# A graph layer on one Trainium2 core: the last turn reordered, and the bias written into h by ScalarE

## The chip, the cores and the metric

The kernel runs on one core of a Trainium2 chip. The metric is the device time of one execution in microseconds (us), the median of several. The granted TensorE clock is given as a share of full speed; 1.0 is 2.4 GHz and 0.5 is 1.2 GHz.

## What is computed

A relational graph convolution with batch norm, a residual and a layer norm over 12,500 nodes of 64 features, 200,000 edges and 64 relations:

```
W = einsum('rb,bio->rio', comp, basis)                  # 64 relation matrices 64x64
msg = x[src] * norm;  seg = etype * N + dst
s = segment_sum(msg, seg)                               # per relation and target
h = relu(einsum('rni,rio->no', s, W) + bias)
res = relu(x @ res_w.T + res_b)
y = h + res;  y = (y - mean(y)) * rsqrt(var(y) + eps) * gamma + beta   # over the nodes
out = layernorm(x + y)                                  # over the 64 features
```

The edges are sorted by target.

## The kernel before

Everything is done by instructions written out by engine; semaphores set the order. h is held transposed in SBUF (`hT`, 64 partitions, a column for each node), and so are x and later y (`xT`).

**Table phase** (to about 665 us). TensorE multiplies 98 tiles of 128 nodes by all 64 relation matrices (L492 to L494); ScalarE and VectorE copy the products from PSUM into a ring of eight units (L677, L848); SP stores them as a table of messages (L338). GpSimd meanwhile gathers the rows of x for 520 edge tiles of 128 edges (the direct tiles, L410, five to a batch, a ring of six batches that lies in `h_arena`), and SP stores these too (L343), on the same queue. In turns 14 to 18 of this phase VectorE writes the bias into five stretches of `hT` (`start_h`, L891), and into the last one (where the ring lay) when all batches are stored.

**Edge phase.** GpSimd gathers one table row for each edge of the other 1043 tiles (L452), 1.25 us for a tile. It is cut into 65 turns of 16 table tiles (four groups, n = 4i + q) and 8 direct tiles. For each group VectorE builds a selection of weights (`selection`, L927, 4 instructions), TensorE sums the rows onto a window of 128 nodes (`sum_group`, L507) and VectorE adds the window to hT (`add_window`, L942). For the direct tiles VectorE builds pair selections (`select_pair`, L949), TensorE sums pairs (`sum_pair`, L530), ScalarE evacuates them (L724), TensorE multiplies all of a turn's by the relation matrices (`transform`, L544, 64 matmuls in two halves) and VectorE adds eight narrow windows (`add_direct`, L963). The transform of turn i runs in turn i + 1.

From turn 25 on, VectorE finishes one chunk of 262 nodes in each turn: y = relu(h) + res (`add_residual`, L969) and its statistics (`chunk_stats`, L975). The low nodes, 0 to 1571, are in four `HEAD` chunks of 394 and 392, and the highest 448 in a last one.

All this lies in an `If` on VectorE, taken where the targets of each tile lie close together; `Else` has slower general ways. The end of the branch before: `last_turn(64)` (L1034), then the direct adds of turn 64, the four `HEAD` chunks, the table sum of the last group (260, three tiles, `narrow_tail`), and the last chunk (L1066 to L1078). Behind the branch the statistics are combined (`bn_aggr`, L1136), the affine map is built, and TensorE, VectorE, ScalarE and GpSimd work through 13 blocks of the output (L637, L1172 to L1190, L752, L468).

The engines' orders in `last_turn` are written out by hand for TensorE (L576) and VectorE (L1034).

Of the kernel before, what the change touches and what calls it, by code (L numbers as in the profile page):

```python
# [33 lines left out]
P = 128  # L34
N_NODES = 12500
N_EDGES = 200000
F = 64
# [5 lines left out]
NODE_TILES = -(-N_NODES // P)  # L43
NODES_PADDED = NODE_TILES * P
ROW = RELS * F
UNIT = 1024
# [32 lines left out]
assert 0 <= GROUPS - FIRST_GROUP - TURNS * QUADS < QUADS  # L79
# [21 lines left out]
CHUNKS = ([(CHUNK_FROM + c * CHUNK, CHUNK) for c in range(CHUNK_TURNS)] + HEAD  # L101
          + [(CHUNK_END, N_NODES - CHUNK_END)])
LAST_DIRECT = (TURNS - 1) * DIRECT_PER_TURN
assert HEAD[-1][0] + HEAD[-1][1] == CHUNK_FROM and 0 < N_NODES - CHUNK_END <= BANK
# [12 lines left out]
def gnn_program(nc, x_rows, x2T, src_cols, type_cols, dst_cols, dst_flat, weight_cols, basis2, compT,  # L117
# [5 lines left out]
    with ctx:  # L123
# [73 lines left out]
        order = h_arena[0:1, UNIT:UNIT + ORDERED + CHUNK_TURNS + DIRECT_TILES + DIRECT_PER_TURN]  # L197
# [65 lines left out]
        h_zeroed = sem("h_zeroed")  # L263
# [8 lines left out]
        window_summed = sem("window_summed")  # L272
        sum_free = sem("sum_free")
# [198 lines left out]
        def _(pe):  # L472
# [27 lines left out]
            def sum_group(q, turn, rhs, width, ready, free, tiles=GROUP, last_rows=P):  # L500
# [8 lines left out]
                last.then_inc(window_summed, 1)  # L509
# [49 lines left out]
            with pe.If((group_span < WINDOW) & (direct_span < NARROW)):  # L559
# [16 lines left out]
                def last_turn(i):  # L576
                    pe.wait_ge(res_free, i)
                    for q in range(QUADS):
                        n = QUADS * i + q
                        if q == QUADS - 1:  # L580
                            transform(i, 0)
                            transform(i, 1)
                        sum_group(q, i, narrow(q), WINDOW, n + 1, n + 1)
                        if q < 2:
                            transform(i - 1, q)
                        if q < QUADS - 1:
                            sum_pair(n, i, q)
                        if q == QUADS - 2:
                            sum_pair(n + 1, i, q + 1)
                        if q == 1:  # L590
                            pe.wait_ge(sum_free, QUADS * i + QUADS + 1)
                            res_chunk(i)
                    pe.wait_ge(res_free, RES_CHUNKS + 1)
                    for n in range(TURNS * QUADS, GROUPS - FIRST_GROUP):
                        sum_group(n % QUADS, n // QUADS, narrow(n % QUADS), WINDOW, n + 1, n + 1,
                                  **tail(FIRST_GROUP + n))
# [643 lines left out]
```

## Time and profile before

| | us |
|---|---|
| median of 3 runs (2021.05 to 2021.83) | 2021.13 |
| the profiled execution | 2022.79 |
| its span in the profile | 2021.0 |
| GpSimd busy | 1495.9 (74%) |
| TensorE matmuls busy | 1542.5 (76%) |
| VectorE busy | 1308.4 (65%) |
| ScalarE busy | 400.7 (20%) |

The page gives shares of the whole span; what a change is worth is read from the stretch in which it lies. A timeline row gives the start, the length, the engine, line and tile, and in brackets the idle time of the engine just before, with what ended it. A row of "x8" merges eight instructions that follow each other. Times are counted from the span's start.

### The profile page before, as it was taken

The page shows a single profiled execution, that of the slowest core. Times are in us where ns is not written, and L with a number is a line of the kernel's source. Part 1 is how long each engine was busy: PE and PEld are TensorE (multiplying, and loading weights), DVE is VectorE, ACT ScalarE, POOL GpSimd, SP SyncE. Part 2 cuts the span into 40 slices and gives each one's busy share as a digit, 9 for nine tenths or more (in the row PEclk, how much of TensorE's full clock was granted, in tenths as well). Part 3 has the DMA queues.
Part 4 walks back from the last instruction along what each step waited for, and adds up shares of the span by engine and source line. Part 5 has one row for each costly group of instructions (what it writes and reads, how often), then busy time and mean ns, then how long its engine had stood idle before and what let it go on. Part 6 is the DMA issues. An engine that isn't in the chain of part 4 may idle for free.

```text
span 2021.0 us, 39408 instructions
## 1 busy us (share of the span) xinstructions
PE 1542.5 (76%) x11215; PEld 994.8 (49%) x11264; DVE 1308.4 (65%) x3225; ACT 400.7 (20%) x560; POOL 1495.9 (74%) x1581
## 2 busy tenths in 40 slices
PE   4897999989985477777777777777777777776775
PEld 2332433333332355656565555565555656555655
DVE  5766766656653566666666666667666666767666
ACT  3333333333332011111111111111111111111112
POOL 7777777777777777777777777777777777777771
PEclk8999999999998789888888889888988898888887
DMA  9999999999999211111111111111111111111111
GB/s 333 357 399 395 394 398 399 397 396 398 386 389 362 47 39 40 39 41 38 41 39 39 39 39 40 39 41 38 41 39 40 38 41 39 40 39 41 39 34 65
DMA packets 163357, 308.10 MB, mean 152 GB/s; under 512 B 38532, under 2 KB 85579, under 8 KB 162989
## 3 DMA queue, kind: packets, MB, share of 16 engines
q1 hardware_dynamic: 111969, 255.67, 32.6%
q0 software_dynamic: 50016, 51.30, 12.5%
q10 hardware_dynamic: 1338, 0.79, 0.1%
q14 instruction: 26, 0.21, 0.0%
q8 instruction: 8, 0.13, 0.0%
HBM read 81.84 MB, written 225.77 MB: 152 GB/s over the span
## 4 chain that ended last, share of the span: by engine, by line
POOL 57%; issue 26%; PE 5%; SPq 5%; DMA 3%; DVE 3%; ACT 0%; POOLq 0%; DVEq 0%
POOL gathered_rows L452 41%; POOL h_arena L410 15%; SPq L338 4%; DMA message_table<-y_stage 1%; PE psum L544 1%; SPq L343 1%; PE psum L637 1%; DMA gathered_rows<-message_table,row_index 1%; DMA row_index<-src_cols 1%; PE psum L492 1%; PE psum L493 1%; PE psum L494 1%; PE psum L507 1%; PE psum L530 0%; DVE y_stage L848 0%
## 5 line engine op out<-in xcount | busy, mean ns | idle before, releaser
L452 POOL DMA_INDIRECT gathered_rows<-message_table,row_index x1043 | 985.0, 944 | 317.8 <-issue 315.4
L507 PE MATMUL psum<-y_stage,gathered_rows 128*64 128x128 f32 x2086 | 418.8, 310 | 366.1 <-DMA gathered_rows<-message_table,row_index 326.6
L410 POOL DMA_INDIRECT h_arena<-x_rows,direct_src x520 | 502.1, 966 | 158.8 <-issue 156.4
L507 PEld LDWEIGHTS psum<-y_stage,gathered_rows 128*64 128x64 f32 x2086 | 242.0, 148 | 565.5 <-DMA gathered_rows<-message_table,row_index 467.4
L949 DVE TENSOR_SCALAR y_stage<-psum,direct_key,weight 128x512 f32<-128x512 f32 x520 | 403.7, 799 | 8.6 <-issue 5.8
L724 ACT COPY y_stage<-psum 128x512 f32<-128x512 f32 x260 | 152.2, 585 | 1153.3 <-PE psum L544 638.3
L848 DVE COPY y_stage<-psum 128x1024 f32<-128x1024 f32 x196 | 239.7, 1224 | 193.7 <-DMA message_table<-y_stage 135.8
L927 DVE TENSOR_SCALAR y_stage<-psum,dst_key,weight 128x128 f32<-128x128 f32 x1044 | 353.0, 395 | 0.5 <-DVE psum L921 0.5
L530 PE MATMUL psum<-y_stage 128*64 128x256 f32 x2080 | 347.7, 428 | 1.6 <-DVE y_stage L949 1.6
L544 PE MATMUL psum<-y_stage,w_pairs 128*64 128x64 f32 x4160 | 320.8, 248 | 0.7 <-ACT y_stage L724 0.7
L493 PE MATMUL psum<-w_mid,x_hm 128*128 128x512 bf16 x784 | 299.6, 382 | 28.1 <-DVE x_hl L830 14.4
L544 PEld LDWEIGHTS psum<-y_stage,w_pairs 128*64 128x64 f32 x4160 | 319.2, 163 | 1.5 <-ACT y_stage L724 1.5
L492 PE MATMUL psum<-w_lowhigh,x_hl 128*128 128x512 bf16 x735 | 281.2, 383 | 49.2 <-DVE y_stage L848 19.6
L494 PE MATMUL psum<-w_high,x_hm 128*128 128x512 bf16 x784 | 299.4, 382 | 0.0
L677 ACT COPY y_stage<-psum 128x1024 f32<-128x1024 f32 x196 | 198.2, 1012 | 404.2 <-DMA message_table<-y_stage 311.0
L942 DVE TENSOR_TENSOR h_arena<-h_arena,psum 64x128 f32 x261 | 72.9, 279 | 293.5 <-PE psum L507 284.4
L530 PEld LDWEIGHTS psum<-y_stage 128*64 128x64 f32 x2080 | 203.7, 151 | 11.8 <-DVE y_stage L949 2.5
L492 PEld LDWEIGHTS psum<-w_lowhigh,x_hl 128*128 128x128 bf16 x784 | 76.3, 97 | 245.4 <-issue 125.0
L963 DVE TENSOR_TENSOR h_arena<-h_arena,psum 64x8 f32 x520 | 76.7, 147 | 111.4 <-PE psum L544 100.3
L494 PEld LDWEIGHTS psum<-w_high,x_hm 128*128 128x128 bf16 x784 | 76.9, 98 | 94.6 <-issue 3.3
L493 PEld LDWEIGHTS psum<-w_mid,x_hm 128*128 128x128 bf16 x784 | 76.8, 98 | 64.1 <-issue 2.2
L825 DVE TENSOR_TENSOR x_rem<-xT,x_hl 64x128 f32<-64x128 bf16 (+1 forms) x98 | 29.6, 303 | 13.3 <-DVE x_hl L823 0.6
(86 smaller groups left out, 399.8 us busy)
## 6 DMA issues: line engine op xcount, KB each, us to landing
message_table<-y_stage SPq DMA_DIRECT2D x392, 512.0 KB, 5.9
gathered_rows<-message_table,row_index POOLq DMA_INDIRECT x1043, 2.4
x_direct<-h_arena SPq DMA_DIRECT2D x104, 160.0 KB, 5.6
y_stage<-x_direct SPq DMA_DIRECT2D x260, 64.0 KB, 1.9
h_arena<-x_rows,direct_src POOLq DMA_INDIRECT x520
xT<-x2T SPq DMA_DIRECT2D x1, 6144.0 KB, 29.9
out<-y_stage SPq DMA_DIRECT2D x12, 256.0 KB, 2.0
h_arena<-basis SPq DMA_DIRECT2D x1, 2048.0 KB, 8.3
```

The source lines that it names most:

```text
L410: pool.indirect_dma_start(out=direct_rows[:, s, k, :], out_offset=None, in_=x_rows, in_offset=bass.IndirectOffsetOnAxis(ap=direct_src[:, t ...
L452: pool.indirect_dma_start(out=gathered_rows[0:rows, slot, :], out_offset=None, in_=table, in_offset=bass.IndirectOffsetOnAxis(ap=row_index ...
L492: nc.tensor.matmul(psum[:, at], x_hl[:, t, :], w_lowhigh[:, at], start=True, stop=False)
L493: nc.tensor.matmul(psum[:, at], x_hm[:, t, :], w_mid[:, at], start=False, stop=False)
L494: last = nc.tensor.matmul(psum[:, at], x_hm[:, t, :], w_high[:, at], start=False, stop=True)
L507: last = nc.tensor.matmul(psum[0:F, q * BANK:q * BANK + width], gathered_rows[0:rows, slot, :], rhs(k, rows), start=(k == 0), stop=(k == t ...
L530: last = nc.tensor.matmul(psum[parity * F:(parity + 1) * F, bank + j * half:bank + (j + 1) * half], direct_x[:, q, j * F:(j + 1) * F], pai ...
L544: last = nc.tensor.matmul(psum[0:F, 6 * BANK:6 * BANK + DIRECT_PER_TURN * NARROW], w_pairs[:, r, :], pair_sums[:, r, :], start=(r == 0), s ...
L677: nc.scalar.copy(stage(t, u), unit_psum(u)).then_inc(act_free, 1)
L848: nc.vector.tensor_copy(stage(t, u), unit_psum(u)).then_inc(dve_free, 1)
L927: last = nc.vector.tensor_scalar(select[:, s, k, :].rearrange("p (n r t) -> p n r t", r=REL_PAIRS, t=2), node_bank, dst_key[:, bass.ds(t, ...
L949: last = nc.vector.tensor_scalar(pair_select[:, q % 2, j, :], key_bank, direct_key[:, bass.ds(t, 1)], weight[:, bass.ds(t, 1)], ALU.is_equ ...
```

## The change

Four things change.

1. The bias is written into `hT` by ScalarE (`begin_h`) and no longer by VectorE, at the same turns of the table phase; the piece where the ring lay is ScalarE's too, and VectorE waits for `h_begun` in its branch.
2. The first three `HEAD` chunks are finished on VectorE in turns 61, 62 and 63, which are written out and no longer part of a loop. The check that the data allow this has three small key instructions in place of one. The chunks' numbers follow.
3. The last turn has a new order on TensorE and VectorE: transform 63 and the direct sums stand ahead of the second group, transform 64 ahead of the fourth; the direct adds of turn 64 and the fourth `HEAD` chunk come before the last window of the turn.
4. The sum of group 260 has a semaphore of its own (`last_summed`), and its window is added behind VectorE's branch, then the last chunk's residual and statistics.

```diff
-CHUNKS = ([(CHUNK_FROM + c * CHUNK, CHUNK) for c in range(CHUNK_TURNS)] + HEAD
-          + [(CHUNK_END, N_NODES - CHUNK_END)])
+HEAD_TURN = TURNS - len(HEAD)
+CHUNKS = [(CHUNK_FROM + c * CHUNK, CHUNK) for c in range(HEAD_TURN - CHUNK_TURN)]
+for h in range(len(HEAD)):
+    CHUNKS += [(CHUNK_FROM + (HEAD_TURN - CHUNK_TURN + h) * CHUNK, CHUNK), HEAD[h]]
+CHUNKS.append((CHUNK_END, N_NODES - CHUNK_END))
...
                 def last_turn(i):
                     pe.wait_ge(res_free, i)
...
+                    n = QUADS * i
+                    sum_group(0, i, narrow(0), WINDOW, n + 1, n + 1)
+                    transform(i - 1, 0)
+                    transform(i - 1, 1)
+                    sum_pair(n, i, 0)
+                    sum_pair(n + 1, i, 1)
+                    sum_group(1, i, narrow(1), WINDOW, n + 2, n + 2)
+                    pe.wait_ge(sum_free, n + QUADS + 1)
+                    res_chunk(i)
+                    sum_pair(n + 2, i, 2)
+                    sum_pair(n + 3, i, 3)
+                    sum_group(2, i, narrow(2), WINDOW, n + 3, n + 3)
+                    transform(i, 0)
+                    transform(i, 1)
+                    sum_group(3, i, narrow(3), WINDOW, n + 4, n + 4)
                     pe.wait_ge(res_free, RES_CHUNKS + 1)
...
+                    sum_group(0, i + 1, narrow(0), WINDOW, n + 5, n + 5, summed=last_summed, **tail(GROUPS - 1))
...
-            with act.Fori(LOAD_TURN, NODE_TILES // 2) as i:
+            with act.Fori(LOAD_TURN, ZERO_TURN) as i:
                 evacuate(i)
+
+            def begin_h(first, end):
+                nc.scalar.copy(hT[:, first:end], cols[:, 0:1].broadcast_to([F, end - first])).then_inc(h_begun, 1)
+
+            act.wait_ge(flag_ready, 1)
+            act.wait_ge(w_copied, 4)
+            act.wait_ge(w_parts, UNITS)
+            act.wait_ge(s_cols, 64)
+            for z in range(RING_AT // ZERO_COLUMNS):
+                begin_h(z * ZERO_COLUMNS, (z + 1) * ZERO_COLUMNS)
+                with act.Fori(ZERO_TURN + z, ZERO_TURN + z + 1) as i:
+                    evacuate(i)
+            begin_h(ROWS_AT, H_COLUMNS)
+            with act.Fori(ZERO_TURN + RING_AT // ZERO_COLUMNS, NODE_TILES // 2) as i:
+                evacuate(i)
+
+            for s in range(RING):
+                act.wait_ge(direct_stored[s], 16 * len(range(s, BATCHES, RING)))
+            begin_h(RING_AT, ROWS_AT)
...
-            for z in range(RING_AT // ZERO_COLUMNS):
-                start_h(z * ZERO_COLUMNS, (z + 1) * ZERO_COLUMNS)
-                with dve.Fori(ZERO_TURN + z, ZERO_TURN + z + 1) as i:
-                    table_turn(i)
-            start_h(ROWS_AT, H_COLUMNS)
...
+                        if head is not None and q == 1:
+                            add_residual(chunk + 1, *HEAD[head])
+                        if head is not None and q == 2:
+                            chunk_stats(chunk + 1, *HEAD[head])
...
+                    dve.wait_ge(sum_free, n + QUADS)
+                    pair(0)
+                    pair(1)
+                    starts = load_bases(base_row, g, QUADS)
+                    selection(g + 1, 1)
+                    window(0)
+
+                    direct_bases = load_bases(direct_base_row, LAST_DIRECT - DIRECT_PER_TURN, DIRECT_PER_TURN)
+                    pair(2)
+                    dve.wait_ge(sum_free, n + QUADS + 1)
+                    for j in range(DIRECT_PER_TURN):
+                        add_direct(i - 1, j, direct_bases[j])
+                    pair(3)
+                    selection(g + 2, 0)
+                    window(1)
+
+                    selection(g + 3, 1)
+                    dve.wait_ge(res_free, i)
+                    add_residual(chunk, at, CHUNK)
+                    window(2)
+
+                    selection(g + 4, 0)
+                    chunk_stats(chunk, at, CHUNK)
+                    last_bases = load_bases(direct_base_row, LAST_DIRECT, DIRECT_PER_TURN)
+                    dve.wait_ge(sum_free, n + QUADS + 3)
+                    for j in range(DIRECT_PER_TURN):
+                        add_direct(i, j, last_bases[j])
+                    dve.wait_ge(res_free, RES_CHUNKS + 1)
+                    add_residual(chunk + 1, *HEAD[-1])
+                    window(3)
+                    chunk_stats(chunk + 1, *HEAD[-1])
+                    dve.wait_ge(sum_free, n + QUADS + 4)
...
-                with dve.Fori(CHUNK_TURN, TURNS - 1) as i:
+                with dve.Fori(CHUNK_TURN, HEAD_TURN) as i:
                     both(i, finish=True)
+                for h in range(len(HEAD) - 1):
+                    both(HEAD_TURN + h, finish=True, head=h)
                 last_turn(TURNS - 1)
...
-                for c in range(CHUNK_TURNS, len(CHUNKS) - 1):
-                    add_residual(c, *CHUNKS[c])
-                    if c > CHUNK_TURNS:
-                        chunk_stats(c - 1, *CHUNKS[c - 1])
-                chunk_stats(len(CHUNKS) - 2, *CHUNKS[-2])
-                narrow_tail(FIRST_GROUP, TURNS)
-                add_residual(len(CHUNKS) - 1, *CHUNKS[-1])
-                chunk_stats(len(CHUNKS) - 1, *CHUNKS[-1])
...
+            last_base = load_bases(base_row, GROUPS - 1, 1)[0]
+            dve.wait_ge(last_summed, 1)
+            last_window = hT[:, bass.ds(last_base, WINDOW)]
+            nc.vector.tensor_tensor(last_window, last_window, psum[0:F, 0:WINDOW], ALU.add).then_inc(last_added, 1)
+            dve.wait_ge(last_added, 1)
+            add_residual(LAST_CHUNK, *CHUNKS[-1])
+            chunk_stats(LAST_CHUNK, *CHUNKS[-1])
```

## Rows read from the trace of the kernel before

**Rows 1.** The page, part 4: the chain that ended last, by engine.

```profile
POOL 57%; issue 26%; PE 5%; SPq 5%; DMA 3%; DVE 3%; ACT 0%; POOLq 0%; DVEq 0%
```

**Rows 2.** The page, part 5: the group of the table gathers.

```profile
L452 POOL DMA_INDIRECT gathered_rows<-message_table,row_index x1043 | 985.0, 944 | 317.8 <-issue 315.4
```

**Rows 3.** Timeline of GpSimd, five gathers of the row of 1563.

```profile
49.02 0.94 POOL L410 DMA_INDIRECT h_arena<-x_rows,direct_src  x1 [0.30 <-issue]
...
216.53 1.72 POOL L410 DMA_INDIRECT h_arena<-x_rows,direct_src  x1 [0.30 <-issue]
...
236.66 1.61 POOL L410 DMA_INDIRECT h_arena<-x_rows,direct_src  x1 [0.30 <-issue]
...
1946.13 1.03 POOL L452 DMA_INDIRECT gathered_rows<-message_table,row_index  x1 [0.30 <-issue]
...
1966.20 0.90 POOL L452 DMA_INDIRECT gathered_rows<-message_table,row_index  x1 [0.30 <-issue]
```

**Rows 4.** Timeline of TensorE in the last turn.

```profile
1950.40 2.94 PE L544 MATMUL psum<-y_stage,w_pairs 128*64 128x64 f32 x31
...
1955.15 1.97 PE L544 MATMUL psum<-y_stage,w_pairs 128*64 128x64 f32 x31
...
1961.65 1.08 PE L530 MATMUL psum<-y_stage 128*64 128x256 f32 x8 [1.25 <-DVE y_stage L949]
...
1965.75 5.67 PE L544 MATMUL psum<-y_stage,w_pairs 128*64 128x64 f32 x64 [0.69 <-ACT y_stage L724]
1971.26 1.83 PE L507 MATMUL psum<-y_stage,gathered_rows 128*64 128x128 f32 x14
```

**Rows 5.** Timeline of VectorE, a copy in the table phase, then the last turn.

```profile
216.21 1.22 DVE L891 COPY h_arena<-cols 64x2048 f32<-64x2048 f32 x1
...
1945.60 0.28 DVE L942 TENSOR_TENSOR h_arena<-h_arena,psum 64x128 f32 x1 [1.27 <-PE psum L507]
1945.91 0.42 DVE L969 SCALAR_TENSOR_TENSOR xT<-h_arena,xT 64x262 f32<-64x262 f32 x1
...
1960.07 2.97 DVE L949 TENSOR_SCALAR y_stage<-psum,direct_key,weight 128x512 f32<-128x512 f32 x4 [0.16 <-DVE h_arena L963]
1962.95 1.35 DVE L927 TENSOR_SCALAR y_stage<-psum,dst_key,weight 128x128 f32<-128x128 f32 x4
...
1973.27 2.16 DVE L963 TENSOR_TENSOR h_arena<-h_arena,psum 64x8 f32 x8 [0.56 <-DVE h_arena L942]
...
1977.03 0.54 DVE L969 SCALAR_TENSOR_TENSOR xT<-h_arena,xT 64x392 f32<-64x392 f32 x1
...
1979.39 0.26 DVE L942 TENSOR_TENSOR h_arena<-h_arena,psum 64x128 f32 x1
...
1980.34 0.62 DVE L975 BATCH_NORM_STATS2 w_lowhigh<-xT 64x6 f32<-64x448 f32 x1
1983.16 1.36 DVE L1136 BATCH_NORM_AGGREGATE mv<-w_lowhigh 64x2 f32<-64x270 f32 x1 [2.20 <-issue]
```

**Rows 6.** The instructions of line L891.

```profile
L891 DVE COPY h_arena<-cols x6: 1152/1220/1553, 216.2 to 667.6; 64x2048 f32<-64x2048 f32 x4, 64x2688 f32<-64x2688 f32 x1, 64x1920 f32<-64x1920 f32 x1
```

**Rows 7.** Busy time by engine in six stretches around these copies: their sum.

```profile
sum 11.55, PE 9.38 PEld 3.99 DVE 10.45 ACT 4.03 POOL 10.57; mean PE 1.56 PEld 0.67 DVE 1.74 ACT 0.67 POOL 1.76
```

**Rows 8.** Timeline of ScalarE, a copy within SBUF.

```profile
48.17 1.90 ACT L682 COPY w_pairs<-h_arena 64x2048 f32<-64x2048 f32 x1
```

**Rows 9.** Timeline of SP's queue, the store of direct batch 30.

```profile
218.64 0.94 SPq L343 DMA_DIRECT2D x_direct<-h_arena  x1
```

**Rows 10.** DMA issues from 200 to 300 us: count, size, median us to landing.

```profile
x_direct<-h_arena SPq DMA_DIRECT2D x17, 160.0 KB, 5.7
```

**Rows 11.** DMA share in tenths, 640 to 665 us in 40 equal slices.

```profile
DMA  9999999998999999999740272020302063302020
```

**Rows 12.** The chain in order of time: from a gather's start to its landing.

```profile
1957.46 2.47 DMA gathered_rows<-message_table,row_index
```

**Rows 13.** A stretch of the last turn: busy times, granted clock, DMA share, GB/s.

```profile
1962.50:1969.50 7.00, 5.96 (x47) 4.51 (x44) 3.27 (x10) 2.45 (x3) 3.69 (x4) 0.52 0.11 23
```

More of the change, by code:

```diff
@@ L196, in gnn_program @@
         ORDERED = GROUPS - 1 - FIRST_GROUP
-        order = h_arena[0:1, UNIT:UNIT + ORDERED + CHUNK_TURNS + DIRECT_TILES + DIRECT_PER_TURN]
+        order = h_arena[0:1, UNIT:UNIT + ORDERED + CHUNK_TURNS + DIRECT_TILES + DIRECT_TILES - HEAD_DIRECT]
         order_max = sb("order_max", [1, 1], f32)
@@ L272, in gnn_program @@
         window_summed = sem("window_summed")
+        last_summed = sem("last_summed")
+        last_added = sem("last_added")
         sum_free = sem("sum_free")
@@ L498, in _, with sum_group @@
             pe.wait_ge(dve_free, 2 * NODE_TILES + 2)
-            def sum_group(q, turn, rhs, width, ready, free, tiles=GROUP, last_rows=P):
+            def sum_group(q, turn, rhs, width, ready, free, tiles=GROUP, last_rows=P, summed=window_summed):
                 pe.wait_ge(select_ready, ready)
@@ L508, in sum_group @@
                                             rhs(k, rows), start=(k == 0), stop=(k == tiles - 1))
-                last.then_inc(window_summed, 1)
+                last.then_inc(summed, 1)
             def tail(g):
@@ L888, in _ @@
                 table_turn(i)
-            def start_h(first, end):
-                nc.vector.tensor_copy(hT[:, first:end], cols[:, 0:1].broadcast_to([F, end - first])
-                                      ).then_inc(h_zeroed, 1)
-            dve.wait_ge(w_copied, 4)
-            dve.wait_ge(s_cols, 64)
-            for z in range(RING_AT // ZERO_COLUMNS):
-                start_h(z * ZERO_COLUMNS, (z + 1) * ZERO_COLUMNS)
-                with dve.Fori(ZERO_TURN + z, ZERO_TURN + z + 1) as i:
-                    table_turn(i)
-            start_h(ROWS_AT, H_COLUMNS)
-            with dve.Fori(ZERO_TURN + RING_AT // ZERO_COLUMNS, NODE_TILES // 2 - 1) as i:
+            with dve.Fori(ZERO_TURN, NODE_TILES // 2 - 1) as i:
                 table_turn(i)
             table_turn(NODE_TILES // 2 - 1, last=True)
-            for s in range(RING):
-                dve.wait_ge(direct_stored[s], 16 * len(range(s, BATCHES, RING)))
-            start_h(RING_AT, ROWS_AT)
             table_stored(dve)
@@ L986, in _, with both @@
             with dve.If((group_span < WINDOW) & (direct_span < NARROW)):
-                dve.wait_ge(h_zeroed, RING_AT // ZERO_COLUMNS + 2)
+                dve.wait_ge(h_begun, RING_AT // ZERO_COLUMNS + 2)
                 dve.sem_inc(turns_added, 1)
                 selection(FIRST_GROUP, 0)
-                def both(i, finish=False):
+                def both(i, finish=False, head=None):
                     first = isinstance(i, int) and i == 0
@@ L999, in both @@
                         adds = q >= 2 and not first
[L1000 removed]
+                        at = CHUNK_FROM + (i - CHUNK_TURN) * CHUNK
+                        chunk = i - CHUNK_TURN + (head or 0)
                         if finish and q == 0:
@@ new lines, in last_turn, with pair, window @@
+                    n = QUADS * i
+                    g = FIRST_GROUP + n
+                    chunk, at = LAST_CHUNK - 2, CHUNK_END - CHUNK
+                    def pair(q):
+                        for j in range(PAIR):
+                            select_pair(n + q, q, j)
+                    def window(q):
+                        dve.wait_ge(window_summed, n + q + 1)
+                        add_window(n + q, q, starts[q])
+                    dve.wait_ge(sum_free, n + QUADS)
+                    pair(0)
```

76 lines of the change are left out of this document (19 added, 57 removed).

## The prediction

> **What bounds the kernel now.** I read four views in this order: the chain that ended last, the groups of instructions, GpSimd's timeline, and then every engine's timeline over the last 80 us. The chain gives GpSimd 57% and "issue" 26% [rows 1]: that is one indirect gather of 944 ns after another with 0.30 us between them [rows 2, 3]. A gather costs 1.25 us, there are 520 + 1043, and none waits for anything. So GpSimd sets the end until its last gather ends at 1966.20 + 0.90 = 1967.10. Behind that lies a tail in which the other engines finish: TensorE's last transform and sums until 1973.09, VectorE's adds and four low chunks until 1980.96, a gap of 2.20 us called "issue", and the aggregate of the statistics at 1983.16 [rows 4, 5]. From there to the end is 37.8 us that the change doesn't touch. Only two things can pay: a shorter row of gathers, or an earlier aggregate. I work in span time: 2021.0 in the profiled execution, whose own time is 2022.79, 1.66 above the median of 2021.13.
>
> **Part 1: ScalarE writes the bias into h.** Six VectorE copies at L891 go [rows 6]. They look free, since VectorE has idle time; the gathers beside them say otherwise. In the six stretches around them GpSimd's six gathers are busy 10.57 us, against 6 x 0.944 = 5.66 [rows 7]: the copies cost 4.9 us of the row that sets the end. One pair: copy 216.21 to 217.43, gather 216.53 to 218.25 [rows 3, 5], so this gather ended 0.82 us after the copy did. The write moves to ScalarE. Nearest row: its copy of the same 64x2048 f32, SBUF to SBUF, takes 1.90 us, and the gather at 49.02, wholly beside it, keeps 0.94 [rows 3, 8]. So I take the whole 4.9 as gain. Bounds: 4.9 if ScalarE disturbs nothing; nothing if it disturbs as VectorE did.
>
> ScalarE pays 4 x 1.90, and by width 2.5 and 1.8 for the other two. In the table phase its evacuations come late by up to 1.9 us at five places, some 10 us if the store stream never made it up. Queued behind are TensorE's units, SP's table stores and, on the same queue, the direct stores that free the gathers' ring. Cover: batch 36's first gather, at 236.66, needs the store of batch 30, issued at 218.64 [rows 3, 9], landed by about 225.3 (5.7 us, the median of such stores there [rows 10]): 11 us spare. At the end the DMA engines leave full load at about 652.5 [rows 11], while the first table gather starts near 664.6; five of the six gains make that 660.5. Eight us spare against at most 10 in the worst sum: 2 us if that cover fails, and I cost it at nothing. VectorE's first selection waits for ScalarE's last piece instead of its own, and comes some 1 us earlier; the sum it feeds has over 10 us before GpSimd needs its slot.
>
> **Part 2: low chunks move into turns 61 to 63.** Each of these turns gets one residual (0.54 us) and one statistics instruction (under 0.62 us) on VectorE [rows 5]. Queued behind them are a turn's selections, and TensorE waits for those. Nothing late follows: in turn 63 VectorE still idles 1.27 us before its last window, waiting for TensorE [rows 5], more than the two together cost. The three extra key instructions before (0.15 us each) cost nothing for the same reason. The three turns are no longer a loop; its back jump (0.46 us of VectorE idle) goes too, beside other work.
>
> The new residuals now run beside gathers. A row warns: the residual 1945.91 to 1946.33 had started when the gather of 1946.13 began, and that gather took 1.03 instead of 0.94, again ending 0.83 after the VectorE instruction [rows 3, 5]. Of 1042 table gathers but the one near 667 it is the only one over 0.96 us, beside 40 such residuals: the others fell elsewhere in a gather. Three residuals of 0.55 us can each cost between 0 and 0.55 - 0.12 = 0.43 us, 1.3 at most; by chance of position about 0.2. I take 0.2. Part 1 and this: GpSimd ends 4.7 us earlier. The Trainium skill (SBUF — State Buffer, section Who interferes with whom) has this as a rule: a VectorE instruction with two SBUF inputs contends with a GpSimd instruction that reads SBUF, and whichever issues first holds the shared ports for the whole instruction. By it each residual could hold a gather for its whole length, 1.65 us for three (0.3 more than my worst); the row at 1946.13 agrees that it happens, and the other residuals show that it is seldom.
>
> **Part 3: the last turn.** I rebuild it in the old execution's time, leaving out the 4.7. Anchors: group 256 is summed by 1950.6, where TensorE's transform 63 begins [rows 4]; gathers land 2.47 us after they start [rows 12], the last one at 1968.7.
> TensorE: both halves of transform 63 next (64 matmuls, the first 31 in 2.94 as before, the rest at 0.064, as the next 31 in 1.97) to 1955.3; direct sums 256 and 257, 8 matmuls in 1.08 each, to 1957.4 [rows 4]. VectorE had finished its first two pair selections by 1948.9 and the window at 1951.0; it now idles until direct sum 256 frees the buffer at 1956.3. Then: pair 258 1.5, eight direct adds 2.2, pair 259 1.5, selection 1.35 [rows 5], to 1963.1. That is the new wait: TensorE's third group stands behind this selection. TensorE: group 258 to about 1964.2, then transform 64, before 1965.75. At 0.064 a matmul it would end at 1968.2; but the granted clock was 0.52 over 1962.5 to 1969.5, which is mostly the lower level of 1.2 GHz [rows 13], and the old transform took 5.67 of the same 64. The new one follows idle of a like size (1.8 us before the last direct sum), so I take a slow start: end 1969.5, bounds 1968.2 and 1970.1. Groups 259 and 260 follow, 1.83 [rows 4]: the last sum is there at 1971.3.
> VectorE: transform done 1969.5; eight adds 2.2, one residual, window, to T = 1972.6. There the branch ends. Before, it was left when the last residual was done, at 1980.31, and the aggregate started 2.85 later, of which 2.20 shows as the gap [rows 5]. I take 2.85 for the jump and 0.35, an estimate from the 0.56 us before the eight adds at 1973.27, for reading the base: the last window's add starts at 1975.8, well after its sum. Then add 0.28, residual 0.62, statistics 0.62, with 0.1 between: the aggregate starts at 1977.4 against 1983.16. Gain 5.8; bounds 5.1 (transform at 1970.1) and 7.1 (1968.2). Of the old tail what has gone is 3.8 us of low chunks less one, and some 1.9 of TensorE; what comes back is that add, residual and statistics stand behind the jump and no longer before it. TensorE's and ScalarE's own jumps have over 6 us before the aggregate is done.
> The Trainium skill (Runtime: NRT & Kernel Launch, section Instruction fetch mechanics) says of such a jump that a taken branch to code outside the window already fetched waits for a DMA. The trace agrees as far as one gap can.
>
> **Sum.** 4.9 - 0.2 + 5.8 = 10.5. The profiled execution: 2022.79 - 10.5 = 2012.3; median 2021.13 - 10.5 = 2010.6. The last 37.8 us stay: its matmuls start at half clock after idle before and after.
>
> **Rivals.** *(a) The jump is hidden or cheap*: TensorE is still summing, or the target is near. For: the page's gap is one instance. Against: VectorE leaves at 1972.6, after the last sum. It gives back 2.8: 2007.8.
> *(b) ScalarE's writes hold the gathers as VectorE's did.* For: it is the same write into the same rows. Against: the gathers beside its 1.90 us copy. It takes 4.9 away: 2015.5.
> *(c) The residuals in turns 61 to 63 hold gathers, each at its worst*: the rule above as a mechanism of this kernel. For: the 1.03 us gather. Against: one in 40. 1.1 more: 2011.7.
> *(d) The last turn is later than rebuilt*, by a further stall between pair 259, its evacuation and the transform, or by reading bases after the jump (the code there is new). 3 us: 2013.6.
> *(e) Slower: straight-line code starves VectorE.* Turns 61 to 63 and the last are four long stretches without a loop; if every some hundred instructions cost the 2.2 us of the jump, that is lost in turns 61 to 64. Idle time of 5 us a turn takes up about two such stalls; it decides from the point where more than 10.5 us stay over at the last turn, about nine stalls: 2025 or more. Against: the old last turn, straight-line too, shows no such gap [rows 5].
> *(f) Little happens*: (b) and (d) together, or something of the table phase comes late by more than its 8 us: about 2018.5.
>
> **Chances.** Forecast 0.62, own range 2008.5 to 2013.0; (a) 0.12, (b) 0.08, (c) 0.05, (d) 0.06, (e) 0.03, (f) 0.04. The range leaves out (e), (f) and some of the far side of (a) and (b): 2007.2 to 2015.6. A measurement of this kernel tells some 0.2%, 4.0 us, from no change: everything below 2017.1 is faster, which is all but (e) and (f).
>
> **What would show it.** Right: no gather over 1.1 us between 210 and 270 and near 667 but ScalarE copies of 1.9 us there; the last gather 4.7 us earlier, at 1962.4; the last transform starting about 1.6 us earlier relative to the last gather; one gap of 2.2 to 3 us before the last window's add; the aggregate at 1972.7 in the new span. Wrong: lengthened gathers beside ScalarE's copies, gaps called "issue" on VectorE within turns 61 to 64, GpSimd waiting for SP's stores near 660, or a last sum later than VectorE's return from the branch.

## The result, and the profile after

The changed kernel takes 2012.73 us (median of 5, 2012.42 to 2014.48), the kernel before 2021.26 beside it (median of 5, 2021.05 to 2023.39): ratio 0.9958, interval 0.9944 to 0.9972. On a second chip the same two gave 2013.36 against 2022.40, ratio 0.9951 (0.9938 to 0.9965). So it is 8.5 to 9.9 us faster, where 10.5 was forecast. In the profiled executions the span went from 2021.0 to 2010.9, by 10.1.

The page of the changed kernel, the chain and the group of direct gathers, beside [rows 1]:

```profile
POOL 52%; issue 25%; SPq 12%; PE 4%; DVE 3%; DMA 2%; ACT 0%; DVEq 0%; POOLq 0%; ACTq 0%
...
L417 POOL DMA_INDIRECT h_arena<-x_rows,direct_src x520 | 497.9, 958 | 158.8 <-issue 153.0
```

GpSimd is still what sets the end, and a gather in itself costs what it did: the 1043 table gathers have a mean of 944 ns, as in [rows 2]. The 520 direct gathers took 502.1 us before and take 497.9 now: 4.2 us, which is the five copies of the table phase.

ScalarE's timeline, its first copy:

```profile
214.24 1.90 ACT L710 COPY h_arena<-cols 64x2048 f32<-64x2048 f32 x1
```

GpSimd's timeline beside the first, in turn 61, and its last gather:

```profile
215.13 0.94 POOL L417 DMA_INDIRECT h_arena<-x_rows,direct_src  x1 [0.30 <-issue]
...
1886.23 1.15 POOL L459 DMA_INDIRECT gathered_rows<-message_table,row_index  x1 [0.30 <-issue]
...
1961.34 0.90 POOL L459 DMA_INDIRECT gathered_rows<-message_table,row_index  x1 [0.30 <-issue]
```

A gather wholly inside ScalarE's 1.90 us copy keeps 0.94, where it was 1.72 beside VectorE's [rows 3]. Beside the six copies no gather takes over 0.95. The gather of 1886.23 is the price of part 2 in this execution: it met a new residual that ran from 1886.02 to 1886.57, and ended 0.81 us behind it. The last gather ends at 1962.24 instead of 1967.10: 4.86 us.

TensorE's timeline of the last turn, to be read beside [rows 4]:

```profile
1945.59 5.08 PE L551 MATMUL psum<-y_stage,w_pairs 128*64 128x64 f32 x63
...
1956.99 1.08 PE L537 MATMUL psum<-y_stage 128*64 128x256 f32 x8 [2.46 <-DVE y_stage L964]
...
1959.77 4.90 PE L551 MATMUL psum<-y_stage,w_pairs 128*64 128x64 f32 x64
1964.51 1.83 PE L514 MATMUL psum<-y_stage,gathered_rows 128*64 128x128 f32 x14
```

And VectorE's, beside [rows 5]:

```profile
1951.65 1.53 DVE L964 TENSOR_SCALAR y_stage<-psum,direct_key,weight 128x512 f32<-128x512 f32 x2 [5.44 <-PE psum L537]
...
1955.40 1.53 DVE L964 TENSOR_SCALAR y_stage<-psum,direct_key,weight 128x512 f32<-128x512 f32 x2 [0.16 <-DVE h_arena L978]
...
1964.88 1.01 DVE L978 TENSOR_TENSOR h_arena<-h_arena,psum 64x8 f32 x4 [2.86 <-PE psum L551]
1966.38 1.01 DVE L978 TENSOR_TENSOR h_arena<-h_arena,psum 64x8 f32 x4 [0.49 <-DVE h_arena L978]
...
1968.03 0.27 DVE L957 TENSOR_TENSOR h_arena<-h_arena,psum 64x128 f32 x1
...
1971.62 0.28 DVE L1169 TENSOR_TENSOR h_arena<-h_arena,psum 64x128 f32 x1 [2.84 <-issue]
...
1973.25 1.37 DVE L1175 BATCH_NORM_AGGREGATE mv<-w_lowhigh 64x2 f32<-64x270 f32 x1
```

The gap called "issue" has moved: it now stands before the last window's add. TensorE had that sum ready at 1966.34 and the add ran at 1971.62. From the last gather's end to the aggregate it was 16.1 us and is 11.0, so the tail gave 5.05. With 4.86 of gathers and 0.2 behind the aggregate that is the 10.1 of the spans. Two new waits stand in these rows: VectorE idles 5.44 us for the first direct sum, and TensorE 2.46 us for VectorE's selection of pair 259, which stands behind eight direct adds (1953.10 to 1955.25).

### The profile page after: what moved, and what is told of

The parts are those of the page before. It is cut to its first block, busy times and chain, and to the rows that moved or that the text cites. A ratio compares the mean times of both kernels' runs of the same rounds, so it can differ in the third digit from the quotient of the medians.

```text
span 2010.9 us, 39356 instructions
## 1 busy us (share of the span) xinstructions
PE 1549.5 (77%) x11264; PEld 993.6 (49%) x11264; DVE 1299.6 (65%) x3221; ACT 411.8 (20%) x566; POOL 1491.0 (74%) x1581
## 4 chain that ended last, share of the span: by engine, by line
POOL 52%; issue 25%; SPq 12%; PE 4%; DVE 3%; DMA 2%; ACT 0%; DVEq 0%; POOLq 0%; ACTq 0%
POOL gathered_rows L459 41%; POOL h_arena L417 10%; SPq L345 9%; SPq L350 3%; PE psum L551 1%; PE psum L642 1%; DMA row_index<-src_cols 1%; DMA gathered_rows<-message_table,row_index 1%; PE psum L514 1%; DMA x_direct<-h_arena 0%; PE psum L499 0%; DMA message_table<-y_stage 0%; PE psum L537 0%; PE psum L500 0%; PE psum L501 0%
## 5 line engine op out<-in xcount | busy, mean ns | idle before, releaser
L417 POOL DMA_INDIRECT h_arena<-x_rows,direct_src x520 | 497.9, 958 | 158.8 <-issue 153.0
L964 DVE TENSOR_SCALAR y_stage<-psum,direct_key,weight 128x512 f32<-128x512 f32 x520 | 403.8, 799 | 16.4 <-PE psum L537 8.9
L499 PE MATMUL psum<-w_lowhigh,x_hl 128*128 128x512 bf16 x784 | 299.8, 382 | 65.6 <-DVE x_hl L854 28.8
```

Of the source, the lines that this page charges most:

```text
L417: pool.indirect_dma_start(out=direct_rows[:, s, k, :], out_offset=None, in_=x_rows, in_offset=bass.IndirectOffsetOnAxis(ap=direct_src[:, t ...
L499: nc.tensor.matmul(psum[:, at], x_hl[:, t, :], w_lowhigh[:, at], start=True, stop=False)
L964: last = nc.vector.tensor_scalar(pair_select[:, q % 2, j, :], key_bank, direct_key[:, bass.ds(t, 1)], weight[:, bass.ds(t, 1)], ALU.is_equ ...
```

## The experiments

The changed kernel, twice, and eleven further ones ran on five chips; every ratio is to the kernel before, taken beside it. The chips differ: before's medians were 2021.26, 2027.08, 2022.40, 2022.83 and 2021.40.

### Part 1 alone, and all but part 1

`bias_only` is the kernel before with this part of the diff alone:

```diff
-                nc.vector.tensor_copy(hT[:, first:end], cols[:, 0:1].broadcast_to([F, end - first])
-                                      ).then_inc(h_zeroed, 1)
...
+                nc.scalar.copy(hT[:, first:end], cols[:, 0:1].broadcast_to([F, end - first])).then_inc(h_begun, 1)
```

> The kernel before, with ScalarE writing the bias into h and nothing else changed. Theory: VectorE's six copies held up six gathers by 4.9 us in all, and GpSimd's row of gathers sets the end. So no gather beside ScalarE's copies is over 1.1 us, the last gather ends near 1962.2 instead of 1967.1, the tail behind it is as long as before (16.1 us to the aggregate), and the time falls by 4.9 us (span near 2016.1). Rival: ScalarE's writes hold gathers up too, or its lateness comes back through the store stream: then the last gather ends near 1967 and the time stays within 1 us of before.

2020.95 against 2027.08: ratio 0.9973 (0.9964 to 0.9982), 5.5 us faster. No gather beside a copy is lengthened. The absolute numbers expected missed: in this execution most gathers take 0.947 us and not 0.944, and over 1563 of them that is up to 4.7 us, so the last one ended at 1967.89. What speaks is the ratio and the gathers beside the copies. The tail behind the last gather missed too: it is 13.4 us and not 16.1, of which more below. The rival of less than 1 us falls.

`bias_back` is the changed kernel with the opposite edit.

> The changed kernel, with the bias written by VectorE again; the last turn and the low chunks stay as changed. Theory: the two parts add up, so this is 4.9 us slower than the changed kernel (span near 2015.8) and 5 us faster than before; the last gather ends near 1967. Rival: the new last turn is set by something other than the last gathers, and the earlier gathers were no use to it: then it is within 1 us of the changed kernel.

2020.91 on the same chip: ratio 0.9972 (0.9962 to 0.9982), 5.7 us faster than before. The changed kernel didn't run on this chip; `add_inside`, described below, is close to it and was 5.1 us faster there (2015.85), where 4.9 was expected. In its profiled execution, `bias_back`'s last gather ends at 1968.90, and gathers of 1.57, 1.56, 1.72, 1.71, 2.12 and 1.49 us are back beside the copies. The other parts are worth about 5.7 us without part 1, which is what two parts that add up give.

The cause of part 1 doesn't rest on the times alone. From 205 to 270 us and near 667 the gathers take 5.0, 4.7 and 4.6 us more than their usual length in the three traces in which VectorE copies (before, `bias_back`, `heads_only`), and 0.2 to 0.4 in the eleven others.

### What it is in the copy

`bias_memset` is the kernel before; VectorE writes the same columns at the same places, but reads nothing. The bias is left out of the result.

```diff
-                nc.vector.tensor_copy(hT[:, first:end], cols[:, 0:1].broadcast_to([F, end - first])
+                nc.vector.memset(hT[:, first:end], 0.0
                                       ).then_inc(h_zeroed, 1)
```

> The kernel before, with VectorE still writing all of h's start at the same six places, but as a memset to zero, which reads nothing (so the bias is left out of the result). Theory: what held the gathers up was the copy's use of the ports that VectorE shares with GpSimd (it reads and writes SBUF at two elements a cycle, 2048 columns in 1.22 us), not a write of this size from VectorE: the memset takes 2.1 us or more, no gather beside it is over 1.1 us, and the time falls by 4 to 5 us as with ScalarE. Rival: any VectorE write into this array holds gathers up while it lasts; then, at 2.1 us each, the six gathers lose more than before, some 8 us, and the kernel is 3 us slower than before.

2017.92 against 2022.83: ratio 0.9975 (0.9966 to 0.9985), 5.0 us faster. The instructions of its line, and GpSimd's timeline inside the first of them, which starts at 217.45:

```profile
L891 DVE MEMSET h_arena<- x6: 1658/1765/2298, 217.4 to 665.0; 64x2048 f32 x4, 64x2688 f32 x1, 64x1920 f32 x1
```

```profile
217.86 0.94 POOL L410 DMA_INDIRECT h_arena<-x_rows,direct_src  x1 [0.30 <-issue]
```

The memset takes 1.76 us, 0.5 longer than the copy (2.1 was expected), and holds nothing up. So it is not that VectorE writes there, nor for how long. What is left is what the copy has and the memset hasn't: it reads SBUF, and it does 2048 columns in 1.22 us and not 1.76. No run here separates these two. This agrees with the Trainium skill (SBUF — State Buffer, section Who interferes with whom), by which a VectorE instruction with at most one SBUF input, outside its two-port modes, doesn't contend with GpSimd, while a copy can enter such a mode.

### What a residual beside gathers costs

Both kernels are the changed one with 144 further instructions in turns 25 to 60, whose result isn't used:

```diff
+                        if finish and head is None:
+                            nc.vector.scalar_tensor_tensor(
+                                out=h_arena[F:P, 1024 + 400 * q:1418 + 400 * q], in0=h_arena[F:P, 0:394], scalar=0.0,
+                                in1=h_arena[F:P, 4096:4096 + 394], op0=ALU.max, op1=ALU.add).then_inc(extra, 1)
```

`crowd_psum` has `in1=psum[F:P, 7 * BANK:7 * BANK + 394]`.

> The changed kernel with one more instruction of a residual's form and width (394 columns, two SBUF inputs, result not used) ahead of each of the four groups in turns 25 to 60: 144 more. Theory: such an instruction holds a gather up when the gather starts while it runs, until 0.83 us after its end, 0 to 0.4 us more than 0.94; a gather starts every 1.25 us and the instruction is 0.55 long, so 20 to 70 gathers between 1160 and 1880 us are over 1.0 us and the last gather ends 3 to 12 us later than in the changed kernel. Rival: the two or three lengthened gathers in turns 61 to 63 have another cause (code fetched for the written-out turns), and here none is.

> The same 144 instructions with their second input read from PSUM instead of SBUF. Theory: one SBUF input doesn't touch what GpSimd needs: no gather between 1160 and 1880 us is over 1.0 us, and the last gather ends where it does in the changed kernel. Rival: it is VectorE's load or its writes that lengthen gathers: then as many as with two SBUF inputs.

With two SBUF inputs 69 gathers of those turns are over 1.0 us, 17.1 us more than 0.944 each in all, and the last gather ends at 1981.07; with one of them in PSUM none is, and it ends at 1964.66. The times, of one execution each, are 2030.08 and 2013.77. The count was in the expected range, 20 to 70; the delay of 16.4 us was not (12 at most). A gather started while one of these instructions ran in 83 of 144 cases, where 0.57 us out of every 1.25 would give about 65 by chance, and each lengthened gather cost 0.25 us. That the excess comes from the turn's rhythm is likely and not shown. One such pair in `crowd_sbuf`, VectorE's timeline and then GpSimd's:

```profile
1300.15 0.57 DVE L1036 SCALAR_TENSOR_TENSOR h_arena<-h_arena 64x394 f32<-64x394 f32 x1
```

```profile
1300.31 1.22 POOL L460 DMA_INDIRECT gathered_rows<-message_table,row_index  x1 [0.30 <-issue]
```

The gather started while the instruction ran and ended 0.81 us after it, and so did all 69, at 0.81 to 0.82. This is the mechanism of the 1.03 us gather in [rows 3] and of the 1.15 us one in turn 61. Of the 71 gathers that had started first none is over 0.96. The rival, code fetched for the written-out turns, falls: turns 25 to 60 are still a loop here.

### Part 2 alone, and parts 1 and 2

`heads_only` is the kernel before with three low chunks in turns 61 to 63:

```diff
-                for c in range(CHUNK_TURNS, len(CHUNKS) - 1):
-                    add_residual(c, *CHUNKS[c])
-                    if c > CHUNK_TURNS:
-                        chunk_stats(c - 1, *CHUNKS[c - 1])
-                chunk_stats(len(CHUNKS) - 2, *CHUNKS[-2])
+                add_residual(LAST_CHUNK - 1, *CHUNKS[-2])
+                chunk_stats(LAST_CHUNK - 1, *CHUNKS[-2])
```

> The kernel before, with three low chunks finished in turns 61 to 63 and nothing else changed (VectorE writes the bias, the last turn and the last add are as before). Theory: the old tail has four residuals and four statistics of low nodes between 1975.59 and 1979.47, 0.48 us each in steady flow; six of the eight instructions go, 2.8 us, and the new residuals hold gathers up by about 0.2 each where they meet one: 2.2 to 2.9 us faster than before. Rival: the last sum of TensorE sets the tail (1973.1), so only what lies behind it counts; it lies before the chunks, so this too gives 2.8, but if the chunks had hidden a wait for the last sum or for the residual product, the gain is under 1 us.

2018.49 against 2022.40: ratio 0.9982 (0.9973 to 0.9991), 3.6 us faster; from the first direct add of turn 64 to the aggregate it is 7.3 us (1970.47 to 1977.78), where the profile before has 9.9: 2.6 gone, as expected. The 3.6 us between the times is more than that, but the interval reaches from 1.8 to 5.5.

`old_last_turn` has parts 1 and 2 and the old last turn.

> The changed kernel with the last turn, and the adds behind it, as before: ScalarE writes the bias and three low chunks lie in turns 61 to 63, but the order of TensorE and VectorE in turn 64 and the place of the last window's add are the old ones. It measures what the new last turn is worth by itself. Theory: the two other parts add up to most of the gain (4.9 to 5.5 and 2.8 to 3.6 us), so this kernel is 7.7 to 9 us faster than before, ratio 0.9955 to 0.9962, and the new last turn is worth 0 to 2 us: in the old order transform 64 meets the lower clock in some executions (5.7 us) and not in others (3.9), in the new order it takes 4.6 to 4.9 in all. Rival, the forecast's split: the last turn and the add behind the branch are worth 3 us by themselves, so this kernel is only 5.5 to 7 us faster than before.

2015.32 against 2021.40: ratio 0.9971 (0.9960 to 0.9981), 6.0 us faster (3.8 to 8.1). 7.7 to 9 was expected, so this missed, and it lies in the rival's range. The difference to the changed kernel's 8.5 to 9.9 would make parts 3 and 4 worth some 2.5 to 3.9 us; but the chips differ and the intervals of the ratios overlap, so the times alone don't refute the 0 to 2 us of my theory. The traces say more.

What varies shows in TensorE's timeline, in the old order at direct sum 259 and transform 64. First the profiled execution before, whose transform 64 is in [rows 4], then `bias_only`:

```profile
1963.09 1.97 PE L530 MATMUL psum<-y_stage 128*64 128x256 f32 x8 [0.36 <-DVE y_stage L949]
```

```profile
1963.53 1.08 PE L530 MATMUL psum<-y_stage 128*64 128x256 f32 x8 [0.35 <-DVE y_stage L954]
...
1965.30 3.94 PE L544 MATMUL psum<-y_stage,w_pairs 128*64 128x64 f32 x64 [0.69 <-ACT y_stage L743]
```

From the first of these matmuls to the last of transform 64 it is 8.33 us at a granted clock of 0.61 before, and 5.71 us at 1.00 in `bias_only`: 2.6 us for the same work. In the new order it is transform 63 that varies most. It took 5.08 us in the changed kernel's execution above, and in `bias_back`:

```profile
1952.12 3.84 PE L551 MATMUL psum<-y_stage,w_pairs 128*64 128x64 f32 x63
```

Set beside each other, with the tail counted from the last gather's end to the aggregate's start, in us:

| profiled execution | last turn | direct sum 259 | transform 63 | transform 64 | tail |
|---|---|---|---|---|---|
| before | old | 1.97 | | 5.67 | 16.06 |
| `bias_memset` | old | 1.87 | | 5.94 | 16.51 |
| `bias_only` | old | 1.08 | | 3.94 | 13.38 |
| `heads_only` | old, part 2 | 1.08 | | 3.94 | 10.95 |
| `old_last_turn` | old, part 2 | 3.41 with 258 | | 3.95 | 11.67 |
| the changed kernel | new | 1.08 | 5.08 | 4.90 | 11.01 |
| `after_again` | new | 1.08 | 4.90 | 4.71 | 10.83 |
| `bias_back` | new | 1.08 | 3.84 | 4.56 | 9.32 |

(Transform 63 is left empty where its two halves run apart from each other.) So part 2 is worth 2.4 us of tail (13.38 to 10.95), between two executions with the same durations. Parts 3 and 4 are worth 1.6 (10.95 to 9.32), between the two that the lower clock slowed least, which is inside the 0 to 2 of my theory. Parts 2 to 4 together give 4.1 us between such executions (13.38 to 9.32) and 5.05 between two slowed ones (16.06 to 11.01). Nor do parts 1 and 2 fail to add up: 4.8 us of gathers and 2.4 of tail, less the 0.9 us that four lengthened gathers in turns 61 to 63 cost in `old_last_turn`, is 6.3, and 6.0 was measured.

These lengthened gathers are the price of the new residuals, and it varies as well: 0.2 us in the profiled execution of the changed kernel, 0.6 in `after_again` (three gathers of 1.19, 1.19 and 1.03 us), 0.7 in `bias_back` and `split_order`, 0.8 in `add_inside`, and 1.1 with five gathers in `early_exit`. The least in any further trace is 0.3, in `heads_only`.

### The branch's end

`after_again` is the changed kernel, beside the next ones.

> The changed kernel itself, again, as the measure for the three kernels beside it. Theory: faster than before by 8 to 10.5 us. The rest of the spread is the stretch of the lower TensorE clock: transform 64 takes 4.0 us where it falls wholly outside it and 5.7 where it falls in it, and the aggregate moves with it. Rival: nothing moves but the gathers, and the kernel is 8 us faster in every execution.

Ratio 0.9951, 9.0 us between the medians, in the expected range. Its tail is like the first: TensorE again idles 2.46 us, the gap is 2.81. The theory named the wrong matmuls: transform 64 took 4.71 us, and it is transform 63 that comes in two lengths.

`add_inside` puts the last add, residual and statistics back into the branch:

```diff
                     window(3)
+                    dve.wait_ge(last_summed, 1)
+                    add_window(n + 4, 0, last_base[0])
                     chunk_stats(chunk + 1, *HEAD[-1])
-                    dve.wait_ge(sum_free, n + QUADS + 4)
+                    dve.wait_ge(sum_free, n + QUADS + 5)
+                    add_residual(LAST_CHUNK, *CHUNKS[-1])
+                    chunk_stats(LAST_CHUNK, *CHUNKS[-1])
```

> The changed kernel, with the last table sum's add, the last chunk's residual and its statistics put back inside VectorE's branch, behind the fourth low chunk. In the changed kernel VectorE leaves the branch at 1968.30, and the add (1971.62), the residual and the statistics (1.63 us together) all follow the jump. Theory: the jump costs 2.85 us from its last wait, wherever it stands, and hides only what was already issued; inside, the last sum is there (1966.3) before VectorE asks for it, so the add costs no wait and the statistics run during the jump: aggregate 0.5 to 0.8 us earlier than in the changed kernel (near 1972.6). Rival, the change's own form: behind the branch is better, because the jump runs beside TensorE's sums: then the aggregate comes later, by up to 1.6 us (near 1974.9).

2015.85 against 2027.08: ratio 0.9946 (0.9932 to 0.9960). From the end of the turn's last window to the aggregate it is 1971.88 to 1976.23, 4.35 us, and in the changed kernel 1968.30 to 1973.25, 4.95. So the place behind the branch costs 0.6 us as the branch stands. The absolute 1972.6 missed, as this execution's gathers take 0.947 us. The changed kernel has no time on this chip, and times couldn't tell 0.6 apart.

`early_exit` moves the other way: VectorE leaves before transform 64 is done, and the eight adds, the fourth low chunk and both last windows follow behind the branch.

```diff
                     chunk_stats(chunk, at, CHUNK)
-                    last_bases = load_bases(direct_base_row, LAST_DIRECT, DIRECT_PER_TURN)
                     dve.wait_ge(sum_free, n + QUADS + 3)
-                    for j in range(DIRECT_PER_TURN):
-                        add_direct(i, j, last_bases[j])
-                    dve.wait_ge(res_free, RES_CHUNKS + 1)
-                    add_residual(chunk + 1, *HEAD[-1])
-                    window(3)
-                    chunk_stats(chunk + 1, *HEAD[-1])
-                    dve.wait_ge(sum_free, n + QUADS + 4)
...
```

> The changed kernel, with VectorE leaving its branch right after the statistics of the last 262-node chunk (about 1962.0), while TensorE still runs transform 64 (done 1964.8); the eight direct adds, the fourth low chunk, and the windows of groups 259 and 260 all follow the jump. Theory: the jump's 2.9 us and the reading of ten bases now run beside the transform, VectorE is back at 1965.2 to 1966, and the aggregate comes 2.5 to 3.2 us earlier than in the changed kernel (1970.1 to 1970.8); the row of gathers stays. Rival: the gap belongs to the code behind the branch wherever VectorE comes from and reading ten bases costs about 0.3 us each: then the gain is under 1 us.

2013.61 on `add_inside`'s chip: ratio 0.9934 (0.9921 to 0.9948), 13.5 us faster than before and 2.2 faster than `add_inside`. Its timeline of VectorE:

```profile
1967.12 0.42 DVE L990 BATCH_NORM_STATS2 w_lowhigh<-xT 64x6 f32<-64x262 f32 x1
1970.16 2.16 DVE L1168 TENSOR_TENSOR h_arena<-h_arena,psum 64x8 f32 x8 [2.62 <-PE psum L551]
...
1975.12 1.37 DVE L1184 BATCH_NORM_AGGREGATE mv<-w_lowhigh 64x2 f32<-64x270 f32 x1
```

The jump is inside the 2.62 us in which VectorE waits for the transform anyway; from the eight adds to the aggregate it is 5.0 us instead of 8.4. The tail is 7.1 us, against 8.7 in `add_inside` and 9.3 in `bias_back` on the same chip, so the gain on the changed kernel is 2.2 us or more, as transform 63 was slower here (4.70 us) than in `bias_back`; 2.5 to 3.2 was expected. The rival of less than 1 us falls.

### The wait of 2.46 us

`split_order` is the changed kernel with:

```diff
+                    transform(i, 0)
                     sum_group(2, i, narrow(2), WINDOW, n + 3, n + 3)
-                    transform(i, 0)
                     transform(i, 1)
...
                     pair(2)
+                    pair(3)
                     dve.wait_ge(sum_free, n + QUADS + 1)
                     for j in range(DIRECT_PER_TURN):
                         add_direct(i - 1, j, direct_bases[j])
-                    pair(3)
```

> The changed kernel with only the further order of the last turn: pair 259 selected ahead of the direct adds of turn 63, the first half of transform 64 ahead of group 258's sum; the branch is left where it was. Theory: the wait of 2.46 us is gone, the last transform ends 2 to 3 us earlier, VectorE leaves the branch near 1965.7 instead of 1968.3, the last sum (gathers landed at 1963.8) is there before it, and the aggregate comes 2 to 2.6 us earlier than in the changed kernel. Rival: VectorE's own row of selections sets the end of the turn, and the gain is under 0.7 us.

2010.40 on `after_again`'s chip: ratio 0.9940 (0.9926 to 0.9954), 3.0 us under the changed kernel's median there, and every execution is under the changed kernel's fastest. TensorE's and then VectorE's timeline:

```profile
1958.94 2.03 PE L551 MATMUL psum<-y_stage,w_pairs 128*64 128x64 f32 x32
```

```profile
1968.17 0.28 DVE L1169 TENSOR_TENSOR h_arena<-h_arena,psum 64x128 f32 x1 [3.09 <-issue]
```

Transform 64 ends at 1960.97, 1.1 us before the last gather starts; in `after_again` it ends 3.2 us after the last gather starts. Not all of these 4.3 us are the new order's: transform 63 took 3.84 us here and 4.90 there, and transform 64 runs at a granted clock of 1.00 now, its halves in 2.05 and 2.03 us. The tail is 6.8 us; beside `bias_back`, whose transform 63 was as short, that is 2.5 less, in the expected 2 to 2.6. The edit moves two things at once, and which of them brings it isn't separated.

`early_exit_2` has both edits.

> VectorE leaves the branch early, and the last turn has a further order: VectorE selects pair 259 ahead of the eight direct adds of turn 63, and TensorE runs the first half of transform 64 ahead of group 258's sum. In the changed kernel TensorE idles 2.46 us before direct sum 259, waiting for that selection. Theory: the last transform ends 2 to 3 us earlier, but VectorE's jump (2.9 us from about 1962.3) then ends last, so the aggregate comes 2.5 to 3.2 us earlier than in the changed kernel and within 0.7 us of the early exit alone. Rival: TensorE's last transform is all that counts; then the two gains add up to over 5 us.

2009.13, ratio 0.9934 (0.9921 to 0.9948), 4.2 us under the changed kernel's median. It is 1.3 under `split_order`'s, but the two overlap (2008.36 to 2010.76, and 2009.39 to 2010.69), so which is faster isn't shown. The tails are 7.1 us here, 7.1 in `early_exit` and 6.8 in `split_order`. The gains don't add up: transform 64 is done at 1963.2, but VectorE's adds start at 1965.91, 2.96 us after its last statistics began, so the jump ends last.

## Why the prediction was right, and where it missed

The direction and the range held; 2010.6 was forecast and 2012.73 measured. 10.5 us were forecast and 8.5 to 9.9 measured, and two terms were off: the residuals, and the tail as it was carried to the median. By its steps:

- **GpSimd sets the end.** Right: 4.86 us off the row of gathers went through to the end, and 16.4 us put on it by `crowd_sbuf` did too.
- **Part 1, 4.9 us.** Right, in size and cause: 5.5 and 5.0 us by two different ways of taking the copy away, and 4.8 us in the gathers beside the copies. The spare time in SP's queue was enough; GpSimd waited for no store. Rival (b) is refuted by the gathers beside ScalarE's copies.
- **The residuals, 0.2 us.** The mechanism was right, the size was right in the profiled execution alone (one gather, 0.21), and that was luck: in the other traces with these residuals it is 0.3 to 1.1 us, mostly 0.6 to 0.9. Rival (c) is a true mechanism and came about half true. A gather held for the instruction's whole length isn't among the records: the dearest one in these turns cost 0.4 us.
- **The tail, 5.8 us.** It gave 5.05 in the profiled execution, just outside the bounds of 5.1 to 7.1. With the 4.86 us of the gathers added back, the eight adds start at 1969.74, where 1969.5 was forecast; that is in part luck, as transform 64 started 0.4 us later than rebuilt and took 0.4 less. Of the 0.7 us missing, 0.24 is this start; 0.31 is in the eight adds, which took 2.51 us and not 2.2, with a gap of 0.49 that `bias_back` doesn't have; and 0.12 is from the branch's end to the last add, 3.32 us and not 3.20. Residual and window took the 0.9 that was forecast. The new wait came from the selections that were named, but it shows one step earlier: 2.46 us before direct sum 259, and only 0.19 before the third group. Its price was never separated; the order of `split_order` takes it away and is worth 2.5 to 3.0 us.
- **The term that was mis-sized: the tail, from the profiled execution to the median.** The sum of 10.5 was worked out against an execution of 2022.79 and subtracted unchanged from the median of 2021.13. The spans moved by 10.1, close to the sum; the medians by 8.5. The execution before had the lower clock at direct sum 259 and transform 64, 2.6 us more than `bias_only` for the same work, and was 1.5 us above its median; `bias_memset`, with the same, was 2.1 above its own, while `bias_only` and `heads_only`, without it, were at or below theirs. So the tail's gain is 5.05 us between slowed executions and 4.1 between those slowed least, and 5.8 for neither. 4.8 for the gathers, less 0.6 for the residuals, and 4.1 to 5.05 for the tail make 8.3 to 9.3 us, beside 8.5 to 9.9 measured. How often an execution is slowed isn't known, as only one of each run has a trace. The forecast treated one execution's clock as the kernel's.
- **Rival (a)**, the jump hidden, didn't happen in the change (3.3 us in the open), but it is what `early_exit` makes true. **(d)** accounts for less than 1 us, **(e)** for nothing: VectorE shows no gap called "issue" over 0.2 us in turns 61 to 63. **(f)** didn't happen.

## What to carry to other kernels

Where GpSimd's row of indirect gathers sets the end, look for what VectorE does beside every lengthened gather, however idle VectorE is. In this kernel each large SBUF-to-SBUF copy cost 0.5 to 1.2 us of the whole time, and a short instruction with two SBUF inputs up to 0.4 us if it was running when a gather started; the same copy on ScalarE, a memset, or one input from PSUM cost nothing. At the end of a long branch leave it while another engine still has to finish, and put the rest behind it: work behind the jump is right only if the jump is hidden. Before carrying a sum to the median, ask which durations of the profiled execution took a lower clock, and whether the next execution will.

## What was not expected

- A gather held up by VectorE ends about 0.8 us after VectorE's instruction if it started second: 0.83 in [rows 3, 5], 0.81 in turn 61, 0.81 in `crowd_sbuf`. So a short instruction costs far less than its length.
- A copy also holds a gather that started first. The copy 236.93 to 238.15 began 0.27 us into the gather of 236.66 [rows 3], and the gather ended at 238.27, 0.12 after the copy; so it went in four of the six pairs before. The one pair that the prediction worked out, 0.82 us, is the other case.
- Where nothing hides VectorE's jump out of the branch, it idles 2.8 to 3.1 us if a base is read behind the branch (2.84, 2.81, 2.98, 3.09), and 2.2 to 2.5 if none is (2.21, 2.35, 2.36, 2.39, 2.48).
- On one chip before's median was 2027.08, and 2021.26 to 2022.83 on the other four. In three of the four profiled executions there the commonest gather took 0.947 us and not 0.944. It isn't the chip alone: `bias_back`'s profiled execution there has 0.944 and was its fastest (2017.84, the others 2020.34 to 2021.95), and one of before's 19 took 2021.91, the others 2025.29 to 2028.59. What sets it isn't known.
